# Two routing groups instead of three: batches 0 to 4, and batches 5 to 7 in one group

## The chip, the cores and the metric

The kernel runs on one core of one Trainium2 chip. The metric is the device time of one execution in microseconds (us); smaller is better. The core has five engines that run side by side, each working through its own list of instructions in order: TensorE (PE, matrix products and transposes), VectorE (DVE), ScalarE (ACT), GpSimd (POOL) and SyncE (SP, which issues plain DMAs). They meet only at semaphores. Data lies in the on-chip memory SBUF, products appear in PSUM, and DMAs move data to and from DRAM. POOL also issues the indirect DMAs, those that gather or scatter 128 rows of DRAM by a list of row numbers.

## The reference, cut to what matters

Input x has 8 batches of 1024 tokens with 256 channels.

```
x = x + conv_attention(groupnorm(x))            # linear attention, 8 heads of 32
t = x as (8, 1024, 256)
t = t + softmax_attention(layernorm(t))         # 8 heads of 32
z = layernorm(t)
gates  = sinkhorn(z @ gate_weight)              # (1024 tokens, 8 experts), 8 iterations, per batch
vals, idx = top_k(gates.T, 128)                 # each expert takes its 128 best tokens
routed = z[idx] @ experts[e] * vals             # 256 x 256 per expert
t = t + scatter(zeros, idx, routed)             # token by token; a later expert overwrites
```

A Sinkhorn iteration divides the gates by their sums over the tokens and then by their sums over the experts. The routing part (Sinkhorn, choice of the best, experts) is independent from batch to batch, but for a batch it can begin only when all tokens of that batch have left the softmax attention.

## The kernel before, in words

The work is cut into ten segments. Segment 0 makes the first batch's linear attention (its "front"). Segments 1 to 8 each hold the softmax attention of one batch b (0 to 7), the front of batch b + 1 and the "store" of batch b - 1 (projection, residual, second layer norm, gate logits, writing of the tokens to DRAM). The last segment holds only the store of batch 7. An attention is dealt in 32 slots ("pairs" of units, each with its scores, exponential and weighing); the other work is laid between them by lists of steps with slot numbers. The last segment has no attention; it has 40 slots and is called the tail here. Within a slot every engine executes its part of the steps in the written order, so the slot numbers fix the order on each engine, and no engine passes a step by.

The routing is added by `add_routing` (L597). Its table `plan` gives, for the attention of a batch (keys 5, 6, 7) or for the tail (key 8), chains of steps as (first slot, last slot, steps), and `spaced` (L590) gives the eight Sinkhorn iterations at a distance in slots. `merged` (L621) spreads a chain evenly over its slots.

What a group is: all batches of a group share the instructions of a Sinkhorn iteration (L1029 to L1039 on PE: a product with ones sums over the tokens; L1483 to L1512 on DVE: a reduction, a reciprocal and a product, twice) and of the selection. The selection (`Routing.selection`, L166) has 51 steps: `rank` (a transpose, PE to ACT to DVE), 16 rounds of three `top` steps (L1513: the eight largest, their positions, their removal; one row for each expert and half batch, always 512 elements long), `lists` and `choose` (L1530 to L1555), which end with the row numbers in `slot_token`. The experts (`Routing.experts`, L169) run over duos of up to two batches of one expert: `pick` (POOL issues one gather of 256 KB for each batch, L1299), `turn` (PE transposes, ACT copies), `expert` (PE product, DVE scales and adds, L1562) and `put` (POOL issues one scatter of 128 KB for each batch, L1309). A pick of a duo is dealt four duos ahead (`LOOKAHEAD`), there are six buffers (`PICKED`), and a put waits until the put of the same batches' expert before it has landed (`same_batches_before`, L158), because a token may belong to several experts.

Before, the groups are batches 0 to 4, batches 5 and 6, and batch 7. Group 0 has its Sinkhorn in the attention of batch 5, its selection in that of batch 6 and its experts from slot 11.25 of the attention of batch 7 into the tail. Group 1 has its Sinkhorn and 34 of its 51 selection steps in the attention of batch 7. The tail holds the rest of both, and all of group 2.

Of the kernel before, what the change touches and what calls it, by code (L numbers as in the profile page):

```python
# [36 lines left out]
B = 8  # L37
# [16 lines left out]
PAIRS = UNITS // 2  # L54
# [10 lines left out]
MAX_ROW = 3 * DH  # L65
RSQRT_SEED = 0x5F3759DF
SAFE_SCORE = 64.0
GROUPS = ((0, 5), (5, 7), (7, B))


def spread(steps, slots):
# [46 lines left out]
def first_order():  # L118

    steps = [x for x in order(False, True, False) if x[0] not in ("zT", "proj", "v", "square", "norms")]  # L120
    rows = [steps.index(("front_rows", t)) for t in range(T)]
    head, tail = steps[:rows[0]], [("front_rows", t) for t in range(T)]
    head.insert(head.index(("gvar",)) + 1, ("center",))
    at = head.index(("sumv",)) + 1
    head[at:at] = [("weights_T", i) for i in range(2 * CH)] + [("bias",)]
    assert steps[rows[0]:] == tail
    early = [*tail[:4], ("zT", 0, 0), ("zT", 1, 0), tail[4], ("proj", 0, 0), tail[5], ("proj", 1, 0), tail[6], tail[7],
             ("zT", 0, 1), ("zT", 1, 1), ("copy_queries", 0), ("proj", 0, 1), ("proj", 1, 1), ("copy_queries", 1),
             ("v", 0), ("v", 1), ("v", 2), ("v", 3),
             ("proj", 2, 0), ("proj", 3, 0), ("proj", 2, 1), ("proj", 3, 1)]  # L130
    squares = [x for j, h in ((2, 0), (3, 0), (2, 1), (3, 1), (0, 0), (1, 0), (0, 1), (1, 1))
               for x in (("square", j, h), ("norms", j, h))]
    return head + early, squares
# [190 lines left out]
def build_attention(nc, ctx, env):  # L324
# [87 lines left out]
    def ended():  # L412

        nc.all_engine_barrier()
        nc.gpsimd.sem_clear(range(nums[0], nums[-1] + 1))
        nc.all_engine_barrier()

    ended()
    routing = Routing(GROUPS)
    segments = [Segment(front=0)] + [Segment(attend=b, front=b + 1 if b + 1 < B else None, store=b - 1 if b else None)  # L420
                                     for b in range(B)] + [Segment(store=B - 1, last=True)]
    add_routing(routing, segments)
    build_segments(nc, env, segments, routing, first_x_loaded=True, shifted_by_max=False)
    ended()
# [165 lines left out]
def spaced(routing, g, first, apart):  # L590


    return [(first + apart * it, first + apart * it + 0.5 * apart, routing.sinkhorn(g, it, it + 1))
            for it in range(SINKHORN_ITERS)]


def add_routing(routing, segments):  # L597


    plan = {5: spaced(routing, 0, 19.75, 1.5),  # L600
            6: [(5.5, 31.0, routing.selection(0))],
            7: [(11.25, 31, routing.experts(0)[:80]), *spaced(routing, 1, 15.25, 1.3),
                (25.0, PAIRS, routing.selection(1)[:34])],
            8: [(0.5, 7.5, routing.experts(0)[80:]), (3.75, 11.5, routing.selection(1)[34:]),
                (11, 28, routing.experts(1)), *spaced(routing, 2, 10, 0.6),
                (15.25, 29.0, routing.selection(2)), (27.5, 40, routing.experts(2))]}
    _, squares = first_order()
    segments[0].deferred = squares
    segments[1].chains = [(0.5, 16, squares, segments[0])]
    for k, chains in plan.items():  # L610
        segments[k + 1].chains = chains
    segments[-1].tail_slots = 40
    early = [("agg", 0), ("agg", 1), ("agg", 2), ("agg", 3), ("store_stats", 0), ("store_rows", 0),
             ("store_rows", 1), ("z2T", 0), ("store_rows", 2), ("z2T", 1), ("store_rows", 3), ("z2T", 2),
             ("gate", 0), ("z2T", 3), ("gate", 1), ("gate", 2), ("gate", 3)]
    segments[-1].early = early
    segments[-2].chains.append((25.50, 32.00, early, segments[-1]))
    segments[-2].base_slots, segments[-1].base_slots = 15, 9
# [1042 lines left out]
```

## Time and profile before

| what | us |
|---|---|
| median of three runs (1469.76 to 1470.66) | 1470.5 |
| the profiled execution | 1469.82 |
| its span, first to last instruction | 1467.1 |
| last attention: softmax part of batch 7 done (the last product of L1602 ends) | 1339.92 |
| group 2: first sums read by DVE | 1360.68 |
| group 2: selection begins on DVE | 1381.98 |
| group 2: row numbers ready | 1425.73 |
| last scatter issued by POOL | 1456.52 |

The profiled execution ran 2.7 us longer than its span; that part lies before the first and after the last instruction. The four points of the tail come from the timelines of the engines and cut the end of the kernel in stages. A stage is judged by what is late in it, not by the mean busy share of the whole span, in which PE is busy for 91%, DVE for 69%, ACT for 59% and POOL for 39%.

### The profile page before, as it was taken

Reading aid. Unit: us, or ns where it says so; the run is one execution under the profiler, and the core shown is the slowest. Engines: PE = TensorE matmul, PEld = TensorE weight load, DVE = VectorE, ACT = ScalarE, POOL = GpSimd, SP = SyncE. Lnnn points to the kernel's source line nnn. Section 1 sums busy time; section 2 is a strip of 40 time slices with the busy share of each in tenths; the row PEclk is TensorE's granted clock in tenths of the full one; section 3 lists DMA queues with packets and bytes.
Section 4 is the critical chain, followed back from the end, with each engine's and each line's share of the span. In section 5 each row is a group of like instructions: output and inputs, shape, how many; then the busy total and the mean of one; then the engine's idle time right before and its main releaser. Section 6 shows DMA issues by size and latency. Waiting matters only on the chain.

```text
span 1467.1 us, 29158 instructions
## 1 busy us (share of the span) xinstructions
PE 1328.1 (91%) x10849; PEld 910.5 (62%) x10849; DVE 1016.0 (69%) x2077; ACT 866.3 (59%) x1261; POOL 575.2 (39%) x1126
## 2 busy tenths in 40 slices
PE   5689989999999999999999999999998999987533
PEld 3555656767676767676767676756666567766422
DVE  3426766858585857586767676787789776899771
ACT  2256657677667767677666767665665667542100
POOL 1432530445134513551245214520554116775443
PEclk9899999999999999999999999999999999999666
DMA  2042003600360037002710272005500266444422
GB/s 79 30 119 69 2 30 87 173 16 26 82 182 15 2 92 191 20 2 74 187 44 2 56 172 77 2 29 116 145 16 2 65 170 189 136 151 135 117 67 81
DMA packets 66786, 119.14 MB, mean 81 GB/s; under 512 B 10705, under 2 KB 46546, under 8 KB 66642
## 3 DMA queue, kind: packets, MB, share of 16 engines
q1 hardware_dynamic: 57682, 90.48, 23.0%
q0 software_dynamic: 8960, 26.75, 6.1%
q8 instruction: 89, 1.46, 0.4%
q14 instruction: 55, 0.45, 0.1%
HBM read 29.11 MB, written 33.55 MB: 43 GB/s over the span
## 4 chain that ended last, share of the span: by engine, by line
PE 60%; DVE 24%; issue 6%; POOL 5%; ACT 3%; DMA 0%; POOLq 0%; DVEq 0%; ACTq 0%
PE shared L937 29%; PE scores L893 12%; PE acc L915 11%; DVE prob_sum L1618 6%; PE acc L912 3%; PE shared L932 3%; DVE acc_sb L1592 2%; DVE bn L1330 2%; ACT probs L1197 2%; DVE work L1526 2%; DVE best_i L1524 2%; DVE best L1522 1%; DVE resid L1336 1%; PE acc L925 1%; DVE bn_x L1383 1%
## 5 line engine op out<-in xcount | busy, mean ns | idle before, releaser
L1197 ACT ACTIVATE probs<-scores 128x1024 f32<-128x1024 f32 x512 | 516.2, 1024 | 176.7 <-PE scores L893 91.5
L893 PE MATMUL scores<-query_stack,key_stack 96*128 96x256 f32 x2048 | 339.9, 307 | 16.1 <-ACT probs L1197 15.8
L1618 DVE TENSOR_TENSOR prob_sum<-prob_sum,probs 128x512 f32<-128x512 f32 x512 | 331.4, 707 | 0.0
L893 PEld LDWEIGHTS scores<-query_stack,key_stack 96*128 96x128 f32 x2048 | 274.3, 191 | 84.2 <-ACT probs L1197 38.8
L915 PE MATMUL acc<-probs,v_all 128*32 128x256 f32 x4096 | 288.2, 388 | 0.0
L1230 POOL TENSOR_TENSOR attn_T<-acc_sb 128x256 f32<-128x256 f32 x56 | 41.4, 740 | 444.3 <-DVE acc_sb L1592 441.3
L937 PE MATMUL shared<-w_sb,chan 128*128 128x512 f32 (+1 forms) x512 | 186.4, 500 | 5.9 <-DVE chan L1427 5.9
L915 PEld LDWEIGHTS acc<-probs,v_all 128*32 128x32 f32 x4096 | 114.5, 110 | 103.6 <-issue 37.6
L937 PEld LDWEIGHTS shared<-w_sb,chan 128*128 128x128 f32 x512 | 91.9, 192 | 62.2 <-issue 57.6
L937 PE MATMUL shared<-chan,w1T 128*128 128x512 f32 x256 | 120.7, 606 | 2.1 <-ACT chan L1124 2.1
L1477 DVE TENSOR_TENSOR lo<-shared,hi 128x512 fp32r<-128x512 f32 x64 | 43.4, 684 | 102.6 <-ACT hi L1150 102.6
L1592 DVE RECIPROCAL acc_sb<-acc_sb 128x256 f32<-128x256 f32 x64 | 111.4, 1740 | 0.0
L1618 DVE TENSOR_TENSOR prob_sum<-probs 128x512 f32<-128x512 f32 x128 | 98.4, 809 | 18.3 <-ACT probs L1197 16.5
L1442 DVE TENSOR_REDUCE ss<-v_all 128x16 f32<-128x512 f32 x64 | 43.8, 685 | 79.8 <-ACT v_all L1138 79.5
L912 PE MATMUL acc<-probs,ones 128*32 128x256 f32 x1024 | 82.5, 395 | 0.0
L1131 ACT ACTIVATE lo<-shared 128x512 f32<-128x512 f32 x64 | 38.0, 595 | 70.5 <-PE shared L937 70.1
L937 PEld LDWEIGHTS shared<-chan,w1T 128*128 128x128 f32 x256 | 46.7, 192 | 50.0 <-issue 49.3
L1482 DVE TENSOR_REDUCE norm_max<-shared 128x1 f32<-128x512 f32 x64 | 43.5, 681 | 38.8 <-PE shared L937 38.8
L1150 ACT ACTIVATE hi<-shared 128x512 fp32r<-128x512 f32 x64 | 37.5, 595 | 51.0 <-PE shared L937 51.0
L937 PE MATMUL shared<-waggT,attn_T 128*128 128x256 f32 x248 | 61.7, 383 | 1.2 <-DVE attn_T L1602 1.2
L937 PE MATMUL shared<-w1T,chan 128*128 128x256 f32 x256 | 61.2, 384 | 0.0
L1241 POOL TENSOR_SCALAR ln_v<-mv 128x4 f32<-128x4 f32 x30 | 9.6, 319 | 130.7 <-DVE mv L1348 129.3
(216 smaller groups left out, 2078.9 us busy)
## 6 DMA issues: line engine op xcount, KB each, us to landing
query_stack<-hi SPq DMA_DIRECT2D x120, 128.0 KB, 2.5
key_stack<-hi SPq DMA_DIRECT2D x120, 128.0 KB, 2.5
x_sb<-in_x_dram SPq DMA_DIRECT2D x8, 1024.0 KB, 5.4
out_dram<-resid SPq DMA_DIRECT2D x16, 512.0 KB, 4.4
tokens_scratch<-resid SPq DMA_DIRECT2D x16, 512.0 KB, 5.7
tokens_scratch<-rows SPq DMA_DIRECT2D x16, 512.0 KB, 3.3
key_stack<-lo SPq DMA_DIRECT2D x60, 128.0 KB, 2.5
query_stack<-lo SPq DMA_DIRECT2D x60, 128.0 KB, 2.5
```

The source lines that it names most:

```text
L893: last = pe.matmul(score_ps[u % 2][:, QB * r:QB * (r + 1)], key_stack[stack, HG * g + r, P * kt:P * (kt + 1)], query_stack[stack, HG * g + ...
L912: pe.matmul(acc[DH * r:DH * (r + 1), QB:2 * QB], ones[:, 0:DH], p[:, QB * r:QB * (r + 1)], start=False, stop=False, skip_group_check=True, ...
L915: last = pe.matmul(acc[DH * r:DH * (r + 1), 0:QB], v_all[:, g, kt, DH * r:DH * (r + 1)], p[:, QB * r:QB * (r + 1)], start=kt == 0, stop=kt ...
L932: last = pe.transpose(ps[:, P * j:P * (j + 1)], m, ident[:, :])
L937: last = pe.matmul(out, stationary, moving, start=j == 0, stop=j == len(pairs) - 1)
L1197: act.activation(probs[:, u % PROBS, :], score_ps[u % 2][:, :], ACT.Exp, scale=DH ** -0.5) \
L1230: pool.tensor_tensor(attn_T[:, g, QB * qb:QB * (qb + 1)], acc_sb[:, 0:QB], acc_sb[:, QB:2 * QB], ALU.mult).then_inc(s["attn_ready"], 1)
L1442: dve.tensor_reduce(ss[:, t, :], squares[:, t % 2, :].rearrange("p (h d) -> p h d", d=DH), AX.X, ALU.add).then_inc(s["squares_summed"], 1)
L1477: read(dve.tensor_tensor(lo[:, j, part].bitcast(F32R), ps[:, :], hi[:, j, part], ALU.subtract), seg, *st)
L1482: read(dve.tensor_reduce(norm_max[:, seg.front, j, h:h + 1], ps[:, :], AX.X, ALU.max), seg, *st)
L1592: dve.reciprocal(acc_sb[:, QB:2 * QB], acc_sb[:, QB:2 * QB]).then_inc(s["recip_ready"], 1)
L1618: dve.tensor_tensor(total[:, part], probs[:, (u - 1) % PROBS, part] if kt == 1 else total[:, part], probs[:, u % PROBS, part], ALU.add).th ...
```

## The change

Batches 5, 6 and 7 become one group. Its Sinkhorn, selection and experts all lie in the tail, at the slots where those of batch 7 alone lay (the experts one slot later). The attention of batch 7 keeps only the experts of group 0, and the last 16 of their steps, in the tail, are spread over slots 0.5 to 20 instead of 0.5 to 7.5.

```
-GROUPS = ((0, 5), (5, 7), (7, B))
+GROUPS = ((0, 5), (5, B))
...
-            7: [(11.25, 31, routing.experts(0)[:80]), *spaced(routing, 1, 15.25, 1.3),
-                (25.0, PAIRS, routing.selection(1)[:34])],
-            8: [(0.5, 7.5, routing.experts(0)[80:]), (3.75, 11.5, routing.selection(1)[34:]),
-                (11, 28, routing.experts(1)), *spaced(routing, 2, 10, 0.6),
-                (15.25, 29.0, routing.selection(2)), (27.5, 40, routing.experts(2))]}
+            7: [(11.25, 31, routing.experts(0)[:80])],
+            8: [(0.5, 20.0, routing.experts(0)[80:]), *spaced(routing, 1, 10, 0.6),
+                (15.25, 29.0, routing.selection(1)), (28.5, 40, routing.experts(1))]}
```

The number of duos stays 40: before, groups 1 and 2 had eight each (two batches, one batch); now group 1 has 16, alternately two batches (5 and 6) and one (7). The number of gathers and of scatters also stays the same: 24 of each for batches 5 to 7.

## Rows read from the trace of the kernel before

**Rows 1.** The page: busy tenths of PE and DVE in 40 slices.
```profile
PE   5689989999999999999999999999998999987533
DVE  3426766858585857586767676787789776899771
```

**Rows 2.** Stretch, us, busy us (x instructions) of PE, PEld, DVE, ACT, POOL; clock; DMA.
```profile
1243.00:1292.00 49.00, 47.62 (x450) 36.28 (x453) 39.17 (x95) 28.08 (x36) 39.18 (x40) 1.00 0.44 130
1292.00:1338.00 46.00, 38.88 (x311) 29.11 (x304) 45.07 (x115) 17.67 (x28) 33.16 (x26) 0.89 0.43 135
1361.00:1382.00 21.00, 12.53 (x45) 10.01 (x46) 12.09 (x60) 1.78 (x3) 9.85 (x11) 0.50 0.45 126
1423.00:1457.00 34.00, 15.31 (x54) 11.26 (x53) 5.05 (x16) 3.06 (x8) 15.49 (x16) 0.65 0.31 93
```

**Rows 3.** Groups of DVE in 1292 to 1338: count, busy us and mean ns.
```profile
L1522 DVE MAX8 best<-work 32x8 f32<-32x512 f32 x11 | 7.4, 676 | 0.1
```

**Rows 4.** POOL in a stretch; two timeline rows (start, us); issue to landing, median us.
```profile
1250.00:1311.40 61.40, 48.41 (x44) 0.99 0.48 147
...
1310.44 0.95 POOL L1299 DMA_INDIRECT chan<-tokens_scratch,slot_token  x1 [0.30 <-issue]
...
1327.42 1.12 PE L1066 MATMUL shared<-ident,chan 128*128 128x128 f32 x4 [2.85 <-DVE v_all L1562]
...
chan<-tokens_scratch,slot_token POOLq DMA_INDIRECT x10, 3.6
```

**Rows 5.** Timelines of POOL and DVE around 1329.5.
```profile
1329.48 3.29 POOL L1299 DMA_INDIRECT hi<-tokens_scratch,slot_token  x1 [0.30 <-issue]
...
1329.45 2.46 DVE L1618 TENSOR_TENSOR prob_sum<-prob_sum,probs 128x512 f32<-128x512 f32 x4
```

**Rows 6.** Timelines of DVE and PE from the last attention to the first sums.
```profile
1339.50 0.42 DVE L1602 TENSOR_TENSOR attn_T<-acc_sb 128x256 f32<-128x256 f32 x1
...
1349.79 2.63 PE L937 MATMUL shared<-lo,hi 128*128 128x256 f32 x8
...
1355.02 0.14 DVE L1379 TENSOR_SCALAR gates<-scores 128x8 f32<-128x8 f32 x1
...
1357.25 0.14 DVE L1379 TENSOR_SCALAR gates<-shared 128x8 f32<-128x8 f32 x1
...
1360.68 0.19 DVE L1486 TENSOR_REDUCE col<-scores 128x8 f32<-128x64 f32 x1
```

**Rows 7.** Sinkhorn: last sums in the tail; groups at 64 and at 320 elements.
```profile
1376.99 0.23 DVE L1486 TENSOR_REDUCE col<-shared 128x8 f32<-128x64 f32 x1 [0.85 <-PE shared L937]
...
L1493 DVE TENSOR_TENSOR gates<-gates,col_r 128x64 f32<-128x64 f32 x8 | 1.8, 225 | 0.3
...
L1493 DVE TENSOR_TENSOR gates<-gates,col_r 128x320 f32<-128x320 f32 x5 | 2.5, 492 | 0.2
```

**Rows 8.** DVE's timeline from the start of the last selection to the row numbers.
```profile
1381.98 0.68 DVE L1522 MAX8 best<-work 16x8 f32<-16x512 f32 x1 [0.59 <-ACT work L1171]
...
1404.37 0.85 DVE L1562 SCALAR_TENSOR_TENSOR hi<-scores,slot_gate,hi 128x256 f32<-128x256 f32 x2
...
1422.32 0.31 DVE L1528 CAST work<-best_i 16x128 f32<-16x128 uint32 x1
...
1425.56 0.17 DVE L1553 TENSOR_TENSOR slot_token<-work,first_token_f 128x8 uint32<-128x8 f32 x1
```

**Rows 9.** POOL's timeline in the last experts (two gathers, two scatters), with PE's product of one batch.
```profile
1426.01 0.98 POOL L1299 DMA_INDIRECT x_sb<-tokens_scratch,slot_token  x1 [3.40 <-DVE slot_token L1553]
...
1428.83 0.96 POOL L1299 DMA_INDIRECT x_sb<-tokens_scratch,slot_token  x1 [1.84 <-issue]
...
1436.62 0.99 POOL L1309 DMA_INDIRECT out_dram<-x_sb,slot_token  x1 [3.07 <-DVE x_sb L1562]
...
1455.56 0.96 POOL L1309 DMA_INDIRECT out_dram<-x_sb,slot_token  x1 [1.70 <-DMA out_dram<-x_sb,slot_token]
...
1433.90 1.92 PE L937 MATMUL shared<-lo,hi 128*128 128x256 f32 x4
```

## The prediction, made before the changed kernel was run

> **What bounds the kernel now.** I read the page's slices first. PE is busy in tenths of nine nearly to the end, then falls off while DVE goes on [rows 1]: an attention part that PE sets, and a tail with other limits. The table of stretches [rows 2] shows where one gives way to the other. From 1243 to 1292 PE is busy for 47.6 of 49 us, so PE sets the pace although group 1's Sinkhorn runs there on DVE. From 1292 to 1338, the end of batch 7's attention, DVE is busy for 45.1 of 46 us and PE for 38.9 at a granted clock of 0.89: DVE sets the pace. The groups of DVE there tell why: the first `top` operation stands 11 times at 676 ns [rows 3], the other two kinds of `top` stand as often at 673 and 664 ns, and with the small loads ahead of them they fill 23.7 us. POOL is the third to watch: from 1250 to 1311.4 it has 44 instructions with nearly no wait but its own pause of 0.30 us after each [rows 4].
>
> In the tail I follow the timelines from the end of the attention (1339.92) to the first sums (1360.68) [rows 6], through eight iterations to 1376.99 [rows 7], the selection from 1381.98 to 1422.63, row numbers at 1425.73 [rows 8], and the experts of batch 7 until POOL's last scatter has been issued at 1456.52 [rows 9]. The last 10.6 us to the end of the span come after it and stay. In the selection DVE is never idle; in the Sinkhorn PE and DVE wait for one another at a granted clock of 0.50, that is 1.2 GHz [rows 2]; in the experts no engine is half busy [rows 2] and latencies rule.
>
> **The change, stage by stage.** I compare the six stages, each as after minus before.
>
> A, **end of the attention**. The `top` operations leave it with 23.7 us of DVE, and the Sinkhorn with eight iterations of 1.65 us of DVE (six operations at 128 elements) and eight small products. DVE then needs about 21 of the 46 us and PE becomes the limit. At a clock of 0.89 some 4 of its 38.9 us are low clock; some 2 us of waiting for the second layer norm's statistics remain, so I put the stretch at 37, a gain of 9, and add 3 from the products and waits of the Sinkhorn before it. POOL limits this: the last gather that PE needs for a `turn` in the attention was issued at 1310.44 by a POOL that had had no break for 60 us, and PE took it up at 1327.42, after waiting for DVE [rows 4]. With 3.6 us from issue to landing [rows 4] PE cannot have it before 1314.0, so 13 us is the most. I take 10, with 5 to 13 as bounds.
>
> One thing holds POOL in this stage that does not go away: the gather issued at 1329.48 took 3.29 us instead of 0.95, and DVE's `prob_sum` additions ran from 1329.45 to 1331.91 [rows 5]; three gathers between 1292 and 1338 show this. The Trainium skill, page "SBUF — State Buffer", says that DVE and GpSimd share a pair of ports under an exclusive lock, but infers that a `tensor_tensor` does not hold up the writing of descriptors. The trace speaks against that inference: the gather ended 0.9 us after the addition. [...]
>
> B, **from the attention to the first sums**, 20.8 us. The selection of group 1 had 18 steps here. The last four gate copies are 2.2 us apart from first to last because `top` steps stand between them, and the first sums are read 3.3 us after the last copy although a wait of 0.85 for the product suffices later [rows 6, 7]. I take 1.8 and 2.5 off. Group 0's experts are now spread to slot 20, so a product of eight matmuls that lay on the chain (2.4 us of it) [rows 6] moves into stage C. Together -6.7 (-4 to -9).
>
> C, **Sinkhorn and rank**, 21.3 us. The width grows from 64 to 192 elements, which no row shows; 192 is halfway between 64 and 320, where one of the six operations takes 225 and 492 ns [rows 7], and all six together 1.29 and 2.73 us. That gives 2.01, or +0.72 an iteration. The two matmuls of the sums get 128 more columns each; at the low clock 256 columns take 0.48 us [rows 9], so +0.48. The seven periods from 1360.68 to 1376.99 are 2.33 us each [rows 6, 7] and become 3.53: +8.4; the last iteration adds 0.7. The moved product of eight matmuls takes 3.8 us at the low clock [rows 9] in the middle of an iteration in which PE is free for some 2.1: +1.6. A second one stands ahead of `rank`, where one stood before. Together +10.7. At the full clock it would be +7; with both products wholly exposed, +13.
>
> D, **selection**, 40.65 us. The 48 `top` steps cost the same whatever the group's size (676 ns for 32 rows [rows 3], 0.68 for 16 [rows 8]). Seven pairs of DVE's expert steps lay among them, at a distance of 0.78 us (one pair stands in [rows 8]): -5.5. One single step of group 0 comes in: +0.4. Together -5.1.
>
> E, **lists and choose**: 3.1 us, a few columns more, +0.3.
>
> F, **experts**, 30.8 us before. Here lies the price. Batch 7 had 8 gathers and 8 scatters; now 24 and 24 follow the row numbers. POOL issues a gather in 0.95 us and a scatter in 0.97 to 0.99, with 0.30 between two [rows 4, 9]: 24 at 1.25 and 24 at 1.28 are 60.7 us in which nothing else of the routing can hide. Group 1's 16 gathers for batches 5 and 6 used to go out during group 2's Sinkhorn and selection, when POOL had nothing else to do; that cover is gone. To this come 0.3 us to start, 0.9 for half of the pause after the first gather (1.84 before, unexplained [rows 9]), and 1.1 until the first scatter: that came 10.6 us after the first gather [rows 9], and POOL has eight gathers of 1.25 to issue before it, while the first duo now has two batches. One more us at the end, where scatters of the same batches follow without gathers between them. F is 64.0, +33.2 (+30 to +38).
>
> PE is no limit in F even at the low clock: four matmuls of one batch take 1.92 us [rows 9], two transposes some 0.4 more, three batches about 6.9, while POOL needs 7.6 for their three gathers and three scatters. A put waits for the landing of the put two duos earlier; before, with one batch left, each scatter waited 1.7 us for it [rows 9], but now at least one gather and one scatter (2.5 us) lie between. The four duos of lead cover the latency of gathers. What PE and ACT have to run in F, they ran before in other stages.
>
> No queue but POOL's carries anything else past the moved steps: its picks wait for `choose`, and nothing but puts of the same group stands behind them. SP's transfers stay where they are; the gathers now wait for the tokens of batch 7 too, which are written 40 us earlier.
>
> **The sum**: -10 - 6.7 + 10.7 - 5.1 + 0.3 + 33.2 = +22.4 us. The profiled execution took 1469.8 us (span 1467.1), so 1492.2; the median of the runs lies 0.7 higher, and I forecast 1493.
>
> **The rivals.** *The end of the attention gives more and the Sinkhorn costs less* (PE at its full clock through the tail, POOL not in the way): A 13, B 9, C +7, D and E as above, F +31: +11, 1481 or 1482. For it: DVE at 98% of a stretch is a strong brake. Against it: the clock is 0.50 in the Sinkhorn before [rows 2], and wider products alone don't fill the waits. Chance 0.15.
>
> *The landings show in F.* If the wait of a put for the put before of the same batches is not covered, because products, copies and scatters line up duo by duo, each of 16 puts would cost some of the 1.7 us that the last scatters show [rows 9]; with 0.8 each, +13: 1506. For it: the last four scatters before. Against it: in the attention POOL worked through 43 transfers of group 0 with almost no such wait [rows 4]. Chance 0.12.
>
> *Not slower: DVE paced the attention from slot 15 on.* If DVE, not PE, set the pace from 1243 to 1338, all 37 us of its routing work there would come off instead of 10: 1493 - 27 = 1466. From 33 us on the change would break even. Against it stands PE's own busy time: 47.6 + 38.9 of the 95 us [rows 2] cannot shrink by more than low clock and small products, some 6 us. Chance 0.03.
>
> **How the numbers follow.** The forecast has 0.70, its bounds 1485 to 1500 by A, C and F. The range reaches over most of the first rival and towards the second: 1481 to 1504. A measurement of this kernel can tell 0.2% (3 us) from no change. Faster: 0.03; same: 0.02; slower: 0.95.
>
> **What would show it.** I am right if the attention ends near 1330, the selection has a single expert step in it, and POOL ends with a run of 48 transfers at pauses of 0.30, some 61 us long. A is wrong if DVE is below 60% from 1292 on and the attention still ends after 1335; C is wrong if a period of the iteration is below 2.9 us; F is wrong if POOL waits for DVE or for landings between its transfers by more than 5 us in all, or if they take other than 0.95 to 0.99 us. A total below 1481 would mean that the end of the attention had another brake than I read.

## The result, and the profile after

The changed kernel takes 1490.96 us (median; 1489.42 to 1491.34) against 1470.39 us before (1469.2 to 1471.8): a ratio of 1.0137 with the interval 1.0124 to 1.0150, so 20.6 us slower. The prediction was 1493, range 1481 to 1504. The profiled execution of after took 1491.64 us, its span 1486.8 us.

The stages, each from a timeline of the two profiled executions. The "mark" is the end of the third of the eight blocks of the last attention, read at the start of its RECIPROCAL of `acc_sb` on DVE (each block has one). Up to the mark the two kernels have the same instructions.

| stage | before, us | after, us | difference | predicted |
|---|---|---|---|---|
| start to the mark | 1232.76 | 1235.78 | +3.0 | 0 |
| A: mark to the end of the last attention | 107.16 | 92.50 | -14.7 | -10 (-13 to -5) |
| B: to the first sums | 20.76 | 16.42 | -4.3 | -6.7 (-9 to -4) |
| C: Sinkhorn and rank | 21.30 | 28.14 | +6.8 | +10.7 (+7 to +13) |
| D: selection | 40.65 | 36.33 | -4.3 | -5.1 |
| E: lists and choose | 3.10 | 3.67 | +0.6 | +0.3 |
| F: experts, to the last scatter's issue | 30.79 | 64.10 | +33.3 | +33.2 (+30 to +38) |
| to the end of the span | 10.6 | 9.9 | -0.7 | 0 |
| outside the span | 2.7 | 4.8 | +2.1 | 0 |

The page's slices of after (busy tenths, 40 slices), to be held against [rows 1]:

```profile
PE   5689989999999999999999999999998999985053
...
DVE  3426766758585858585858575888788786575911
POOL 1432530445044513441345134511473037761075
```

DVE's 8, 9 and 9 at the end of the attention are gone. The last five slices show the new tail: in one PE is idle while DVE selects (its 0, DVE's 9), and in the last two POOL is at 7 and 5 while DVE is at 1.

Stretches of after (us; busy us and instructions of PE, PEld, DVE, ACT, POOL; granted clock; DMA share and GB/s): the first three blocks past the mark, the last two, Sinkhorn with rank; then the experts.

```profile
1235.78:1293.09 57.31, 53.15 (x501) 40.70 (x500) 35.95 (x62) 31.61 (x42) 44.81 (x43) 1.00 0.43 132
1293.09:1328.28 35.19, 34.37 (x310) 25.85 (x308) 27.13 (x64) 18.49 (x28) 26.96 (x28) 1.00 0.57 178
1344.70:1372.84 28.14, 14.56 (x44) 10.47 (x42) 17.99 (x54) 1.57 (x3) 2.19 (x3) 0.59 0.04 14
...
1412.84:1476.94 64.10, 33.37 (x144) 24.72 (x144) 10.88 (x25) 7.85 (x16) 46.64 (x48) 0.87 0.48 146
```

The same two parts of the attention before:

```profile
1232.76:1290.06 57.30, 55.28 (x516) 42.58 (x514) 47.30 (x110) 31.86 (x42) 44.34 (x44) 1.00 0.44 134
1290.06:1339.92 49.86, 41.45 (x322) 30.73 (x322) 48.86 (x119) 19.19 (x30) 34.64 (x27) 0.90 0.44 135
```

These six rows hold most of the lesson of stage A. The first three blocks take 57.30 and 57.31 us: taking the Sinkhorn out (DVE from 47.3 to 36.0 us) gained nothing. That the two agree to 0.01 us is chance, since four other executions with the schedule of after took 57.5 to 59.5. The last two blocks take 49.86 and 35.19: the whole gain lies here, where DVE was busy for 48.86 of 49.86 us.

DVE's timeline of after (start us, us, then the instruction and the wait ahead of it), from the end of the attention to the row numbers; it answers to [rows 6 to 8]:

```profile
1327.85 0.43 DVE L1600 TENSOR_TENSOR attn_T<-acc_sb 128x256 f32<-128x256 f32 x1
...
1344.70 0.36 DVE L1484 TENSOR_REDUCE col<-scores 128x24 f32<-128x192 f32 x1 [0.72 <-PE scores L935]
...
1351.44 0.36 DVE L1484 TENSOR_REDUCE col<-shared 128x24 f32<-128x192 f32 x1 [1.16 <-PE shared L935]
...
1355.35 0.35 DVE L1484 TENSOR_REDUCE col<-shared 128x24 f32<-128x192 f32 x1
...
1358.71 0.36 DVE L1484 TENSOR_REDUCE col<-scores 128x24 f32<-128x192 f32 x1 [1.16 <-PE scores L935]
...
1368.81 0.36 DVE L1484 TENSOR_REDUCE col<-shared 128x24 f32<-128x192 f32 x1 [1.16 <-PE shared L935]
...
1372.84 0.69 DVE L1520 MAX8 best<-work 48x8 f32<-48x512 f32 x1 [0.18 <-ACT work L1169]
...
1378.82 0.46 DVE L1560 SCALAR_TENSOR_TENSOR v_all<-scores,slot_gate,v_all 128x256 f32<-128x256 f32 x1
...
1408.95 0.22 DVE L1526 CAST work<-best_i 48x128 f32<-48x128 uint32 x1
...
1412.64 0.20 DVE L1551 TENSOR_TENSOR slot_token<-work,first_token_f 128x24 uint32<-128x24 f32 x1
```

From 1355.35 to 1358.71 is one undisturbed iteration, 3.36 us; from 1351.44 to 1355.35 is the one with the moved product in it, 3.91 us. The one `SCALAR_TENSOR_TENSOR` at 1378.82 is the single expert step left in the selection.

POOL's timeline of after in the last experts, which answers to [rows 9]: the first gather, the first scatter, and the last scatters.

```profile
1413.12 0.98 POOL L1297 DMA_INDIRECT chan<-tokens_scratch,slot_token  x1 [32.11 <-DVE slot_token L1551]
...
1424.30 0.99 POOL L1307 DMA_INDIRECT out_dram<-chan,slot_token  x1 [1.45 <-DVE chan L1560]
...
1466.65 0.98 POOL L1307 DMA_INDIRECT out_dram<-v_all,slot_token  x1 [0.30 <-issue]
...
1473.45 0.96 POOL L1307 DMA_INDIRECT out_dram<-x_sb,slot_token  x1 [2.03 <-DVE x_sb L1560]
...
1475.98 0.96 POOL L1307 DMA_INDIRECT out_dram<-x_sb,slot_token  x1 [0.30 <-issue]
```

POOL has 48 transfers in 64.10 us: 46.64 us of issuing, 48 pauses of 0.30 (14.4 us), and 3.1 us of everything else, most of it the 1.45 ahead of the first scatter and the 2.03 near the end. That is the price of the change in one row.

### The profile page after: what moved, and what is told of

Read it like the earlier page. It is cut to its first block, busy times and chain, and to the rows that moved or that the text cites. A ratio compares the mean times of both kernels' runs of the same rounds, so it can differ in the third digit from the quotient of the medians.

```text
span 1486.8 us, 28957 instructions
## 1 busy us (share of the span) xinstructions
PE 1325.0 (89%) x10823; PEld 904.5 (61%) x10823; DVE 980.6 (66%) x1941; ACT 866.2 (58%) x1260; POOL 571.0 (38%) x1126
## 4 chain that ended last, share of the span: by engine, by line
PE 60%; DVE 18%; issue 9%; POOL 6%; ACT 4%; DMA 2%; POOLq 0%; DVEq 0%; ACTq 0%
PE shared L935 29%; PE scores L891 12%; PE acc L913 10%; DVE prob_sum L1616 6%; PE acc L910 3%; PE shared L930 3%; DVE acc_sb L1590 2%; DVE bn L1328 2%; ACT probs L1195 2%; PE acc L923 1%; DVE resid L1334 1%; DVE bn_x L1381 1%; POOL out_dram L1307 1%; DVE lin_out L1334 1%; DVE lo L1475 1%
## 5 line engine op out<-in xcount | busy, mean ns | idle before, releaser
L1178 ACT ACTIVATE hi<-scores 128x512 f32<-128x512 f32 (+1 forms) x13 | 6.5, 499 | 98.3 <-PE scores L1064 98.3
```

## The experiments

What two executions of one kernel differ by before the mark is large (over all runs the mark lies between 1230.7 and 1237.3 us, though the instructions up to it are the same). For runs with one time I therefore read stages from the profile, and compare the time from the mark to the issue of the last scatter: 223.8 us before, 241.2 after, 17.4 more.

Three theories were to be told apart. **(1)** The price is POOL's issue rate in F. **(2)** The gain in A is the lifting of a DVE that had become the pace, by the selection steps, not by the Sinkhorn. **(3)** The routing work could have stayed in the attention, either earlier in it or with something else taken from DVE. The rivals were a PE or landing limit in F, and a gain in A that stems from the Sinkhorn or from PE's clock.

**What gave the gain in A?** Before, with all 51 selection steps of group 1 in the tail and its Sinkhorn left where it was:

```
-            7: [(11.25, 31, routing.experts(0)[:80]), *spaced(routing, 1, 15.25, 1.3),
-                (25.0, PAIRS, routing.selection(1)[:34])],
-            8: [(0.5, 7.5, routing.experts(0)[80:]), (3.75, 11.5, routing.selection(1)[34:]),
+            7: [(11.25, 31, routing.experts(0)[:80]), *spaced(routing, 1, 15.25, 1.3)],
+            8: [(0.5, 7.5, routing.experts(0)[80:]), (3.75, 11.5, routing.selection(1)),
```

> The kernel before (three groups) with only the 34 selection steps of group 1 moved from batch 7's attention into the tail. Theory (these steps on DVE were the brake of the attention's end): counted from the last full block before slot 15, the attention ends 8 to 12 us earlier than before, and no gather on GpSimd takes over 2 us any more. Rival (the Sinkhorn of group 1 is the larger part, or PE is the limit anyway): under 5 us earlier. The tail gets 33 steps of 0.76 us and rank on DVE, some 26 us, so the total is 1482 to 1488 us by the theory.

Measured: A 92.18 us, 15.0 less than before, more than the 8 to 12 of the theory. No gather took over 2 us; one scatter did (2.46). The two parts of A, in the columns used above:

```profile
1236.94:1294.25 57.31, 55.42 (x518) 42.86 (x517) 47.30 (x110) 31.88 (x42) 44.65 (x43) 1.00 0.43 132
1294.25:1329.12 34.87, 34.34 (x311) 26.13 (x310) 27.03 (x64) 18.23 (x28) 27.40 (x25) 1.00 0.54 167
```

The selection alone gives the whole gain and the Sinkhorn's removal nothing: the first part is 57.31 us with the Sinkhorn in it, as it was 57.31 without. In all three kernels POOL has 44.3 to 44.8 us of work there in 43 or 44 instructions, and nearly all have a pause of 0.30 behind them: 44.65 + 43 x 0.30 = 57.6. POOL has no slack there. Before, PE had none either. What it waited for in these three blocks (us in total, times, longest) and its 55.28 us of work fill the 57.30:

```profile
PE shared L937 <- DVE gates L1506: 1.0, 1, 1.0
PE shared L937 <- DVE gates L1379: 0.9, 2, 0.4
```

After, PE has 2.1 us less work in them and waits 3.3 us for gathers instead (rows in the next section): the pace passed from PE to POOL. This is read from the traces; no run took transfers out of the stretch. The selection costs the tail more than it gave: B became 41.88 us (+21.1), and the kernel took 1483.79 us (the kernel before took 1473.91 beside it). Theory 2 holds.

**What sets the pace of F?** After, with a fill of 512 elements on POOL ahead of each put of group 1 (16 fills), and after, with each transpose of group 1's `turn` done twice on PE:

```
 # pool_pad, in put, ahead of the scatters
+                    if routing.duos[d][0] == 1:
+                        link(pool.memset(prob_sum[:, 0:BANK], 0.0))
...
 # pe_pad, in turn
-                    for c in range(CH):
+                    for c in [x for _ in range(1 + (routing.duos[d][0] == 1)) for x in range(CH)]:
```

> The changed kernel with one extra GpSimd fill (128 x 512) ahead of each of the 16 puts of group 1. Theory (GpSimd's issue is the pace of the last experts): the stage from the row numbers to the last scatter grows from 64.1 us by nearly the whole of the 16 fills with their waits, so by 10 to 16 us if one costs 0.6 to 1.0. Rival (landings or PE are the pace and GpSimd only fits in): the stage grows by less than 3 us.

> The changed kernel with each transpose of group 1's experts on PE done twice, 48 more transposes pairs of work, some 0.45 us of PE for a batch at the full clock, 11 us in all. Theory (GpSimd's issue is the pace of the last experts): the stage from the row numbers to the last scatter stays at 64 us, at most 1.5 us longer by its beginning and end. Rival (PE's work or the latency from gather to scatter is the pace): 5 to 11 us longer.

Measured with the fills: F 71.89 us, 7.8 more. A stretch of POOL's timeline, the group of the fills (count, busy us, mean ns) and the stretch of F:

```profile
1442.58 0.96 POOL L1297 DMA_INDIRECT x_sb<-tokens_scratch,slot_token  x1 [0.30 <-issue]
1443.54 0.54 POOL L1307 MEMSET prob_sum<- 128x512 f32 x1
1444.36 0.99 POOL L1309 DMA_INDIRECT out_dram<-hi,slot_token  x1 [0.28 <-POOL prob_sum L1307]
...
L1307 POOL MEMSET prob_sum<- 128x512 f32 x16 | 8.6, 540 | 1.9 <-DVE chan L1562 1.9
...
1414.22:1486.11 71.89, 39.64 (x144) 29.08 (x144) 10.87 (x24) 7.84 (x16) 55.37 (x64) 0.74 0.43 130
```

A fill takes 0.54 us and the pause moves behind it (0.28 instead of 0.30), so each adds 0.52: 16 make 8.3, and 7.8 came out. What POOL gets is paid nearly one for one. That is less than expected, because I had put a fill at 0.6 to 1.0 us. Note the clock of 0.74: PE ran slower here, took 39.64 us for its 144 instructions, and it still did not matter.

Measured with the doubled transposes:

```profile
1414.84:1479.56 64.72, 36.97 (x192) 30.14 (x192) 10.87 (x24) 7.85 (x16) 46.77 (x48) 0.90 0.48 144
```

PE's 3.6 us more (I had planned for 11, so the test is weaker than meant) cost 0.6 us. PE is not the pace; the slower PE of the run with the fills says the same. The landings aren't either, since the pauses stayed at 0.30. Theory 1 holds.

**What did the wider spread of group 0's last experts bring?** After, with these 16 steps packed again as they were before:

```
-            8: [(0.5, 20.0, routing.experts(0)[80:]), *spaced(routing, 1, 10, 0.6),
+            8: [(0.5, 7.5, routing.experts(0)[80:]), *spaced(routing, 1, 10, 0.6),
```

> The changed kernel with one part undone: the last 16 steps of group 0's experts lie again at slots 0.5 to 7.5 of the tail. Theory (the spread moves PE's products off the way to the first sums, at a price in the Sinkhorn): the first sums come about 2 us later after the end of the attention than in the changed kernel (18 to 19 us instead of 16.4), and the time from the first sums to the selection falls by 0.5 to 1 us (27.2 to 27.6 instead of 28.1); total within 2 us of the changed kernel. Rival (the product that now stands between the gates costs as much as the one that was moved away): the first sums come at 16 to 17 us as in the changed kernel. All other stages as there.

Measured: B 17.22 us against 16.42 (16.66 to 16.76 in three other executions with the spread), C 27.45 against 28.14, and 242.6 us from the mark to the last scatter against 241.2. The spread takes 0.5 to 0.8 from B, so my 2.4 there was too large. What it gives back in C is not settled: the other three executions with the spread have 27.51, 28.83 and 29.29, at granted clocks of 0.60, 0.57 and 0.51, and this run has 0.55. The total stays within 2 us, nearer to the rival than to the theory.

**Could the selection have stayed in the attention, earlier?** Group 1's Sinkhorn ends before slot 25 and DVE has room between. So, in the kernel before, three closer schedules:

```
-            7: [..., *spaced(routing, 1, 15.25, 1.3), (25.0, PAIRS, routing.selection(1)[:34])],
 # early_a
+            7: [..., *spaced(routing, 1, 15.25, 1.0), (23.0, PAIRS, routing.selection(1)[:34])],
 # early_b
+            7: [..., *spaced(routing, 1, 15.25, 0.6), (20.0, PAIRS, routing.selection(1)[:34])],
 # early_c; the other steps, [25:], in the tail
+            7: [..., *spaced(routing, 1, 15.25, 0.6), (20.0, PAIRS, routing.selection(1)[:25])],
```

> The kernel before with group 1's Sinkhorn at 1.0 instead of 1.3 slots and its 34 selection steps from slot 23 instead of 25. Theory (DVE is overfull only from slot 25 on and has room before, because GpSimd's transfers pace slots 16 to 24): the attention ends some 4 to 5 us earlier, the tail stays, 1465 to 1467 us. Rival (DVE's work costs the same wherever it stands in the attention, or the closer Sinkhorn stalls PE): within 2 us of the kernel before.

> As early_a, with the Sinkhorn at 0.6 slots and the 34 selection steps from slot 20. Theory: the steps fill the room that DVE has from slot 20 to 25 (some 8 us), the attention ends 7 to 10 us earlier, the tail stays, 1460 to 1464 us, faster than both kernels. Rival: the Sinkhorn's round trips at 0.6 slots stall PE and eat it, 1468 us or more.

> As early_b, with 25 instead of 34 selection steps in the attention and the other 26 in the tail. Theory: the attention ends 12 to 15 us earlier than before, since no DVE work is left over; the tail grows by the nine steps, 7 us; 1462 to 1465 us. If it is faster than early_b, DVE is still overfull there with 34 steps; if slower, the room holds all 34.

Measured against the kernel before (1470.3 us): 1477.87, ratio 1.0046 (1.0029 to 1.0063); 1475.43, 1.0029 (1.0015 to 1.0042); 1476.41, 1.0041 (1.0027 to 1.0055). All three are slower, none faster; from the mark to the last scatter they take 3.5, 4.0 and 7.1 us more. The second block past the mark in the second of them (early_b), two products of its Sinkhorn on PE, and what DVE did ahead of the later one; then the same block of before:

```profile
1259.33:1287.81 28.48, 22.03 (x178) 16.75 (x180) 20.07 (x53) 11.11 (x15) 15.54 (x15) 0.88 0.32 101
...
1263.65 0.77 PE L937 MATMUL shared<-gates,ones 128*128 128x128 f32 x2 [2.98 <-DVE gates L1506]
...
1272.56 0.46 PE L937 MATMUL shared<-gates,ones 128*128 128x128 f32 x2 [2.70 <-DVE gates L1506]
...
1269.73 2.47 DVE L1618 TENSOR_TENSOR prob_sum<-prob_sum,probs 128x512 f32<-128x512 f32 x4
1272.13 0.28 DVE L1506 TENSOR_TENSOR gates<-gates,row_r 128x128 f32<-128x128 f32 x1
```

```profile
1253.44:1271.58 18.14, 17.14 (x165) 13.04 (x164) 15.31 (x38) 10.23 (x14) 14.16 (x14) 1.00 0.51 153
```

A closer Sinkhorn makes PE stand in its own queue for `gates`, up to 3 us at a time: the product at 1272.56 waited for a `gates` that DVE had placed behind 2.47 us of the softmax's additions. The block takes 10.3 us longer and the clock falls to 0.88. It lies ahead of slot 20, so no selection step is in it: this is the Sinkhorn alone. The next block, which has the first selection steps where before had Sinkhorn iterations, and the last two, in the same run; then the next block of before:

```profile
1287.81:1306.95 19.14, 17.98 (x166) 13.54 (x158) 18.94 (x40) 10.88 (x15) 15.63 (x12) 1.00 0.35 111
1306.95:1349.76 42.81, 38.80 (x315) 28.49 (x314) 38.99 (x96) 18.21 (x29) 32.72 (x27) 0.92 0.48 152
...
1271.58:1290.06 18.48, 18.34 (x171) 14.03 (x169) 15.64 (x39) 10.79 (x14) 14.38 (x13) 1.00 0.44 136
```

With selection steps that block takes 0.7 us more than before, and the last two blocks take 42.81 instead of 49.86 us. So DVE had room for the selection from slot 20 on; what it had no room for is the closer Sinkhorn, which costs more than the end gains. With nine steps fewer (early_c) A is 4.7 us shorter than in early_b and the rest 7.8 us longer. This half of theory 3 fell for these schedules. The selection begins behind the Sinkhorn, which at 1.3 slots lasts to slot 25, so it could not be tried earlier by itself.

**Could DVE give up something else instead?** In the softmax, DVE sums the exponentials of six of a block's eight tiles in `prob_sum` by five additions, and PE sums the others by a product with ones. In the last two blocks, where DVE was the pace, one addition per block instead of five; the waits that count the additions follow it:

```
+    def added_of(blk):
+        return 1 if segments[-1].last and blk >= (all_attends - 1) * G * NQB + 6 else added
+    def summed_before(blk):
+        return 2 * sum(added_of(n) for n in range(blk))
...
-                for r in range(HG if kt > added else 0):
+                for r in range(HG if kt > added_of(blk) else 0):
...
-                if not 1 <= kt <= added:
+                if not 1 <= kt <= added_of(u // T):
```

In the kernel before, for two blocks:

> The kernel before (three groups, plan as before) with less of the softmax sums on DVE in the last two blocks of the last attention: two of eight tiles are added on DVE instead of six (one pair of additions for each block instead of five), the others go to PE as products with ones. DVE loses 8 pairs of additions of 1.24 us, 9.9 us in all; PE gains 8 times four pairs of matmuls, 3.5 us. Theory (DVE is the brake from slot 25 on and PE has room): the attention ends 5 to 8 us earlier, the tail is as before, 1462 to 1466 us, faster than both kernels. Rival (GpSimd's transfers or PE are as near a limit as DVE): within 3 us of the kernel before.

for three blocks (`+ 5`):

> As ones_a, with the last three blocks instead of two. Theory: the third block lies ahead of slot 25, where GpSimd and PE set the pace and DVE has room, so it brings nothing more than ones_a, or costs up to 2 us of PE. Rival (DVE brakes that block too): another 2 to 4 us earlier.

and in the changed kernel, for two:

> The change made on ones_a instead of on the kernel before: two groups, and in the last two blocks the sums mostly on PE. Theory (the change's only gain is that it takes DVE's brake off the attention's end, and ones_a has done most of that): without the selection PE and GpSimd pace the end, so the relief brings nothing more and PE's 3.5 us come on top; 1490 to 1494 us, no better than the changed kernel, and the change costs some 30 us against ones_a. Rival (the two gains add up): 1481 to 1485 us.

Measured: for two blocks 1461.4 us (1460.22 to 1463.07) against 1468.93, ratio 0.9949 (0.9936 to 0.9963): faster than both kernels. The last two blocks in it:

```profile
1289.78:1332.20 42.42, 40.62 (x386) 30.06 (x386) 39.69 (x103) 19.17 (x30) 26.89 (x27) 1.00 0.51 159
```

They take 42.42 instead of 49.86 us: DVE has 9.2 us less to do, PE has 64 instructions more and yet no more busy time, since its clock is 1.00 instead of 0.90. A tail of nearly the same lengths as before follows (21.0, 16.3, 5.0, 40.6, 3.5 and 29.6 us). For three blocks: 1464.47, ratio 0.9967 (0.9955 to 0.9978); the first three blocks past the mark take 59.03 us instead of 57.31, since there DVE was not the pace and PE gets more. In the changed kernel: 1488.15 against 1469.78, ratio 1.0135 (1.0116 to 1.0154), the same as without it (I had expected 1490 to 1494); A is 95.59 instead of 92.50 us. The two remedies answer the same brake and don't add up. Against the best kernel here the change costs 27 us (1488.15 - 1461.4).

## Why the prediction was right, step by step

The total was 2 us off (1493 against 1490.96), the sign and its chance were right, and so was the mechanism of the price, with its size right to 0.1 us. But the terms of the tail and of A missed by -5.7 us in all (the table's stages A to the end: +16.7 in unrounded lengths, against +22.4), and +5.2 us came from where I had put nothing: the 3.0 ahead of the mark and the 2.1 outside the span. Of the 3.0, 2.8 us had arisen in the first 194 us, where both kernels run the same instructions and the granted clock differs (last section): that is chance, not the change. Outside the span, executions of the changed kernel show 3.5 to 4.8 us and those of the kernels with three groups 1.5 to 2.8, but the changed kernel with the ones 1.9 to 2.1; the cause stays open. So the total owes its closeness to luck: it is better than its parts.

**A: the stage was right, the size was too small, and the bound was wrong.** I credited 9 us in the last two blocks and 3 us in the Sinkhorn before, and cut the 12 to 10. Measured were 14.7 and 0.0. The 9 came from PE's busy time less some low clock plus 2 us of waiting; the clock was right (0.90 became 1.00), but the waiting left with the `top` steps too: PE was busy for 34.37 of 35.19 us, after 41.45 of 49.86. Of the 14.7, then, 7.6 us are waiting that is gone and 7.1 are PE's busy time. Part of these 7.1 us is work that went to other stages: eight of the expert product's matmuls (1.9 us by the group's own time) and the transposes of `rank` (0.6) are no longer there, and most of the rest goes with the clock. The bound of 13 rested on the earliest `turn` at POOL's pace, 13 us ahead of 1327.42 [rows 4], and took the 12.5 us from that `turn` to the end of the attention as given. After:

```profile
1319.89 0.66 PE L1064 MATMUL shared<-ident,chan 128*128 128x128 f32 x4
```

Counted from the mark the `turn` came 10.5 us earlier, inside the bound, and the rest shrank from 12.5 to 8.4 us, which the bound had left out. The 3 us of the Sinkhorn were the step that failed outright. PE's 47.6 of 49 us [rows 2] were read rightly as the pace, but I had taken POOL's 44 instructions with nothing but their pauses [rows 4] as a limit for later only. POOL had no slack there either, so what PE gave up it then waited for. Who PE waits for in the first three blocks after (us in total, times, longest) shows what the freed time turned into:

```profile
PE shared L1064 <- DMA chan<-tokens_scratch,slot_token: 1.7, 1, 1.7
...
PE shared L1064 <- DMA hi<-tokens_scratch,slot_token: 0.8, 1, 0.8
PE shared L1064 <- DMA x_sb<-tokens_scratch,slot_token: 0.8, 1, 0.8
```

**B: right in sign, 2.4 us too much.** The moved product was worth 0.5 to 0.8 us there, not 2.4 (the run that moves it back). The rest of B gave 3.5 to 3.8 us, where I had put 1.8 + 2.5 = 4.3: between the last gate products stands a product of another expert, which I had not charged:

```profile
1340.56 2.05 PE L935 MATMUL shared<-lo,hi 128*128 128x256 f32 x4
```

**C: right in mechanism, three sizes off.** The interpolation held: `gates<-gates,col_r` takes 358 ns at 192 elements, exactly between 225 and 492 [rows 7]. An undisturbed period is 3.36 us instead of 3.53, above the 2.9 at which I would have been wrong: seven such make 7.2 us of increase, not 8.4. The moved product showed 0.55 us of its length (3.91 - 3.36) in its iteration, not 1.6, and 0.1 to 0.8 in three other executions. From the last sums to the selection it took 4.03 us after 4.99, where I had put 0.7 more. Part of this is the clock: it was 0.59 here. In the execution with the fills it was 0.51, as before, and the same stage took 29.29 us (+8.0, with 4.89 for the last part); at 0.60, in the one with the doubled transposes, 27.51. The first rival's C (+7) and A (13) were nearer than mine, but not for its reason in C: the clock was 0.59, far from full.

**D and E** were within 0.8 and 0.3 us: 36.33 us for 16 rounds are 2.27 each, with 48 rows in place of 16.

**F: right.** 24 gathers and 24 scatters at 0.94 to 0.99 us and 0.30 between them, 64.10 us against 64.0. Both ends of it (0.3 at the start, 1.1 ahead of the first scatter) were there as 0.28 and 1.15 over the pause. Two small terms cancelled: the 0.9 for half of the pause behind the first gather was not needed (0.30 instead of 1.84), and the 1.0 at the end came as 1.7 (a wait of 2.03 instead of 0.30). The rival of the landings is out: POOL's waits make 3.1 us in all. So is a PE limit. The rival of 1466 is out by stage A itself: the first three blocks got no shorter when 11.4 us of DVE left them.

**The long gathers** [rows 5]. That a gather can be held beside `prob_sum` without any `top` step is borne out by runs that have no `top` step in the attention. The one with the doubled transposes:

```profile
1321.73 2.49 DVE L1616 TENSOR_TENSOR prob_sum<-prob_sum,probs 128x512 f32<-128x512 f32 x4
...
1322.48 2.59 POOL L1297 DMA_INDIRECT x_sb<-tokens_scratch,slot_token  x1 [0.30 <-issue]
```

The gather ends at 1325.07, 0.85 us after the additions. The Trainium skill, page "SBUF — State Buffer", section "Who interferes with whom", infers that `tensor_tensor` does not hold up the writing of descriptors. The rows show that a gather was held beside it, but not in which of its steps, and I called the inference refuted too soon: a gather also reads its row numbers (`slot_token`) from SBUF, and since nearly its whole usual length of 0.95 us lies behind the last addition, it may have waited at its start. That the three long gathers stay fell: the profiled execution of after has none over 1.6 us in the stage, with a gather just beside the same additions:

```profile
1319.43 2.48 DVE L1616 TENSOR_TENSOR prob_sum<-prob_sum,probs 128x512 f32<-128x512 f32 x4
...
1320.18 1.39 POOL L1297 DMA_INDIRECT x_sb<-tokens_scratch,slot_token  x1 [0.31 <-issue]
```

Nor are the `top` steps without a part. Four executions with selection steps in the attention and all additions in place have 15 transfers over 2 us, five without such steps have 3. Most transfers beside the additions are not caught; what decides it stays open.

## What to carry to other kernels

When a step moves to the end of a kernel, count its transfers at the issuing engine's rate as well as its arithmetic: 16 gathers and 16 scatters that had gone out beside other work cost 33 us there, more than twice the 14.7 that the end of the attention gave. When two engines look saturated in one stretch, multiply the count of the third's instructions by busy time plus pause before crediting a gain: here POOL was as full as PE, and relieving DVE gave nothing for three blocks and everything for the two after. And before moving work out of the stretch where an engine is the pace, look for other work of the same engine in just that stretch that an idle share of another engine can take: four additions a block handed to PE gave 7.5 us, without a price in the tail.

## What the runs showed of the hardware that was not expected

An indirect DMA on POOL can be held until DVE's `prob_sum` additions (`tensor_tensor`, 128x512, four in a row) are over: all 18 transfers of more than 2 us in the twelve profiled executions (2.06 to 3.69 us instead of 0.95) ended 0.82 to 0.87 us after the end of such an addition.

In the last experts the issue rate is remarkably even: a gather of 256 KB takes 0.94 to 0.99 us of POOL, a scatter of 128 KB 0.95 to 1.00, each followed by 0.30. In the attention some take 1.0 to 1.5 us. A short POOL instruction between two of them takes the pause with it.

Identical instructions reached the mark between 1230.7 and 1237.3 us, a spread of 6.6 us; from there one and the same stretch of three blocks took 57.30, 57.31, 57.31 and 57.32 us in four kernels (before, after, the selection moved, ones in two blocks), and 57.5 to 59.5 in four further executions with the schedule of after. The spread at the mark goes with TensorE's clock in the first 280 us: the granted clock there was 0.95 in the five executions that reached the mark by 1233.4 us, 0.93 or 0.94 in the four from 1233.6 to 1235.9, and 0.91 in the three from 1236.9 on. What makes the clock differ, and the spread in the three blocks, stays open.
